# Second layer norm by rows, its operands turned by DMA instead of by TensorE

## The chip, the cores and the metric

One Trainium2 chip, one core of it. The time is the device time of the whole kernel in microseconds. TensorE does the matrix products, VectorE (DVE), ScalarE (ACT) and GpSimd (POOL) the elementwise work, and SyncE (SP) issues all the DMAs, on one queue.

## The reference

```
mod = (silu(c) @ wmod).reshape(4, 6, 1, 512)        # sa, ca, ga, sb, cb, gb
h = layernorm(x) * (1 + ca) + sa                     # x: 4 x 2048 x 512
x = x + ga * attn(h)                                 # decayed running sum, group norm, Wo
h = layernorm(x) * (1 + cb) + sb                     # the second layer norm
u = silu(h @ W1.T) * (h @ W3.T)                      # hidden width 2048
x = x + gb * (hadamard(u) @ W2.T)
```

(Cut: the attention-like part, and the clamping of ga and gb.) The Hadamard transform over the hidden width is folded into W2 ahead of time.

## The kernel before, in words

Tokens come in 16 tiles of 512 (T), four to a batch. Phase 1 does the first half of the reference tile by tile and writes each tile's x1 to DRAM; beside it the weights of the feed-forward part are prepared. Its last tiles also make the operands of the first pair. Phase 2 does the feed-forward part for **pairs** of tiles, NS = 8 pairs (`st`), each in two halves of the hidden width (`hb = 2 * st + half`). Every product is done on fp32 values split into a high and a low fp16 half, with three matmuls (high by high, high by low, low by high), and every block product is one of seven of Strassen's scheme (Winograd's form): seven products of sums stand for eight of blocks. The operands made of the layer norm are called B11, B21, B22 (blocks) and T1 to T4 (sums) and lie in `hop`: for each operand its high and low halves for two groups of 128 channels, channels on the partitions. Those of the weights are A11 to S4.

A half consists of eight **steps** (`hidden_step`, `it` 0 to 7), in each of which TensorE does seven products of six 128x512 matmuls (L1912, L1914, L1916), and of a **down projection** (`down`, seven products of 48 128x256 matmuls, L1988, L1990, L1991, by the names A11, A12, S1, S2, S3, A22, S4). The order within a step is A11, A12, then the fourth and (further down) the third product of the step before it, S2, S1, S3. Step 0 has neither a fourth nor a third. Each product waits for the elementwise work that frees its bank: the third product waits for `c22_done`, VectorE's addition at L1627, the S3 product of a step for `u2_copied`, a copy by ScalarE (L799 is the line of all its copies), the S2 product of the down projection for `q1_copied`, two such copies.

Each engine follows its own list in order and waits in it: whatever stands behind a waiting instruction waits too. The second layer norm of pair `st + 1` is computed while pair `st` runs. SyncE loads both x1 tiles in the first half (`xh`, L583), after the hidden weights' load of step 0 (L533), which waits for that half's first third product. VectorE normalises them at the end of the first half (`layer_norm2`, L1145 to L1156), with POOL's power L681 in between. In the second half TensorE transposes them in fp32 into banks, 8 groups of four (`ln2_transposes`, L1702): four in steps 1 to 4 and four within the down projection. ScalarE evicts them with scale and shift by channel (`modulate2`, L832), POOL forms the sums (`combine_h`), ScalarE and VectorE make the halves (`high_h`, `low_h`, L1438).

SyncE's list in a half: eight loads of hidden weights (896 KB, L533, three steps ahead of use, each waiting for a third product) and seven loads of down weights (512 KB, L557). Four buffers hold the down weights, so the first of the seven, the weights of the S3 product, waits for `q1_ready` (the A11 product's end), and so on.

## Time and profile before

| | |
|---|---|
| median of 3 runs | 2538.99 us (2538.76 to 2539.88) |
| profiled execution | 2539.5 us, its span 2537.7 us |
| TensorE (PE) busy | 2500.9 us, 99% of the span |
| VectorE (DVE) busy | 1821.1 us, 72% |
| ScalarE (ACT) busy | 1091.9 us, 43% |
| GpSimd (POOL) busy | 971.1 us, 38% |
| mean granted TensorE clock | 0.997 |

A busy TensorE is the union of its matmuls, which overlap in the rows: a 128x512 matmul is shown with 379 ns, and the next starts 216 ns after it. Times of a timeline count from the span's start.

### The profile page before, as it was taken

What the parts mean: (1) busy time and instruction counts of PE and PEld (TensorE: products, weight loads), DVE (VectorE), ACT (ScalarE), POOL (GpSimd) and SP (SyncE); (2) the same over time, 40 slices, a digit from 0 to 9 for tenths busy, and PEclk for the clock granted to TensorE, in tenths of its full rate; (3) what the DMA queues carried; (4) which work ended last, traced back from release to release, by engine and by line L of the source; (5) the groups of instructions that cost most, each with busy time, mean ns of one, the idle gap of its engine ahead of it and who ended that gap; (6) DMA issues with size and microseconds to landing.
All of it is one profiled execution on the core that took longest, in us unless ns stands there. A gap on an engine that the chain in (4) does not pass through costs nothing.

```text
span 2537.7 us, 37364 instructions
## 1 busy us (share of the span) xinstructions
PE 2500.9 (99%) x14384; PEld 1405.6 (55%) x14384; DVE 1821.1 (72%) x2254; ACT 1091.9 (43%) x1570; POOL 971.1 (38%) x692
## 2 busy tenths in 40 slices
PE   7999999999999999999999999999999999999999
PEld 2444444444444756657475665747566574756656
DVE  7888889978776676768567676756767675675655
ACT  3225535444465353444425344442534444253433
POOL 0113435346564344235234423523442352344323
PEclk9999999999999999999999999999999999999999
DMA  7353564646556325323532532353253235324321
GB/s 255 130 171 111 151 208 138 211 151 195 178 191 255 102 102 187 121 84 111 201 102 102 188 120 84 112 200 102 102 188 119 84 112 199 102 102 156 118 85 72
DMA packets 154520, 361.93 MB, mean 143 GB/s; under 512 B 56936, under 2 KB 72680, under 8 KB 146800
## 3 DMA queue, kind: packets, MB, share of 16 engines
q1 hardware_dynamic: 154352, 359.67, 41.8%
q8 instruction: 108, 1.77, 0.3%
q14 instruction: 60, 0.49, 0.1%
HBM read 287.26 MB, written 59.80 MB: 137 GB/s over the span
## 4 chain that ended last, share of the span: by engine, by line
PE 93%; POOL 3%; DMA 2%; issue 1%; DVE 1%; ACT 0%; SPq 0%; POOLq 0%; ACTq 0%; DVEq 0%
PE bank L1912 15%; PE bank L1914 15%; PE bank L1916 15%; PE bank L1991 8%; PE bank L1990 8%; PE bank L1988 8%; PE bank L1694 6%; PE bank L1696 6%; PE bank L1695 6%; PE bank L1871 1%; PE bank L1873 1%; PE bank L1872 1%; PE bank L1702 1%; POOL arena L739 1%; PE bank L1740 1%
## 5 line engine op out<-in xcount | busy, mean ns | idle before, releaser
L1912 PE MATMUL bank<-arena 128*128 128x512 f16 x1792 | 679.8, 379 | 0.7 <-ACT arena L799 0.7
L1914 PE MATMUL bank<-arena 128*128 128x512 f16 x1792 | 679.8, 379 | 0.0
L1916 PE MATMUL bank<-arena 128*128 128x512 f16 x1792 | 679.8, 379 | 0.0
L799 ACT ACTIVATE arena<-bank 128x512 f32<-128x512 f32 (+1 forms) x502 | 297.0, 596 | 861.2 <-PE bank L1916 696.7
L1988 PE MATMUL bank<-arena 128*128 128x256 f16 x1792 | 488.7, 273 | 0.0
L1991 PE MATMUL bank<-arena 128*128 128x256 f16 x1792 | 488.7, 273 | 0.0
L1990 PE MATMUL bank<-arena 128*128 128x256 f16 x1792 | 488.7, 273 | 0.0
L799 ACT ACTIVATE arena<-arena 128x512 f16<-128x512 f32 (+3 forms) x440 | 386.9, 923 | 126.6 <-POOL arena L770 39.8
L765 POOL TENSOR_TENSOR arena<-arena 128x512 f32<-128x512 f32 x64 | 95.1, 1485 | 608.8 <-DVE arena L1597 409.6
L1694 PE MATMUL bank<-arena 128*128 128x512 f16 x768 | 292.9, 381 | 7.2 <-DVE arena L1197 4.8
L1695 PE MATMUL bank<-arena 128*128 128x512 f16 x768 | 292.9, 381 | 0.0
L1696 PE MATMUL bank<-arena 128*128 128x512 f16 x768 | 292.8, 381 | 0.0
L1916 PEld LDWEIGHTS bank<-arena 128*128 128x128 f16 x1792 | 175.0, 98 | 211.7
L1912 PEld LDWEIGHTS bank<-arena 128*128 128x128 f16 x1792 | 175.0, 98 | 204.9 <-ACT arena L799 1.2
L1914 PEld LDWEIGHTS bank<-arena 128*128 128x128 f16 x1792 | 175.1, 98 | 203.5
L792 POOL TENSOR_TENSOR arena<-arena 128x512 f32<-128x512 f32 x128 | 160.8, 1269 | 133.0 <-DVE arena L1652 133.0
L1631 DVE TENSOR_TENSOR arena<-arena,bank 128x512 f32<-128x512 f32 x128 | 87.9, 687 | 151.7 <-PE bank L1916 151.7
L714 POOL TENSOR_TENSOR arena<-arena 128x512 f32<-128x512 f32 x64 | 88.1, 1382 | 278.4 <-DVE arena L1478 117.9
L1990 PEld LDWEIGHTS bank<-arena 128*128 128x128 f16 x1792 | 175.1, 98 | 25.8
L1988 PEld LDWEIGHTS bank<-arena 128*128 128x128 f16 x1792 | 175.0, 98 | 25.4
L1991 PEld LDWEIGHTS bank<-arena 128*128 128x128 f16 x1792 | 175.0, 98 | 20.6
L768 POOL TENSOR_TENSOR arena<-arena 128x512 f32<-128x512 f32 x64 | 87.5, 1367 | 253.2 <-DVE arena L1644 253.2
(170 smaller groups left out, 3554.4 us busy)
## 6 DMA issues: line engine op xcount, KB each, us to landing
arena<-w_scratch SPq DMA_DIRECT2D x128, 896.0 KB, 4.6
arena<-w_scratch SPq DMA_DIRECT2D x112, 512.0 KB, 3.5
arena<-x SPq DMA_DIRECT2D x32, 1024.0 KB, 5.9
arena<-x_scratch SPq DMA_DIRECT2D x30, 1024.0 KB, 6.9
x_scratch<-arena SPq DMA_DIRECT2D x16, 1024.0 KB, 3.9
w_scratch<-arena SPq DMA_DIRECT2D x8, 1792.0 KB, 8.8
arena<-w SPq DMA_DIRECT2D x8, 1024.0 KB, 4.9
arena<-w2t SPq DMA_DIRECT2D x8, 1024.0 KB, 7.7
```

The lines of the kernel that those rows point to most:

```text
L765: nc.gpsimd.tensor_tensor(s3, x, y, ALU.subtract).then_inc(s_done, 1)
L792: nc.gpsimd.tensor_tensor(channels(x1[u], tp, h), channels(x1[u], tp, h), two_chunks(act1[tp]), ALU.add).then_inc(y_done, 1)
L799: return nc.scalar.activation(dst, src, ACT.Copy, scale=scale)
L1694: nc.tensor.matmul(psum, a_hi, b_hi, start=(i == 0), stop=False)
L1695: nc.tensor.matmul(psum, a_hi, b_lo, start=False, stop=False)
L1696: last = nc.tensor.matmul(psum, a_lo, b_hi, start=False, stop=(i == len(pairs) - 1))
L1912: nc.tensor.matmul(psum[:, :], buf[:, kk, 2 * w, :], hop[:, h, 2 * kk, :], start=(first and kk == 0), stop=False, skip_group_check=True)
L1914: nc.tensor.matmul(psum[:, :], buf[:, kk, 2 * w, :], hop[:, h, 2 * kk + 1, :], start=False, stop=False, skip_group_check=True)
L1916: end = nc.tensor.matmul(psum[:, :], buf[:, kk, 2 * w + 1, :], hop[:, h, 2 * kk, :], start=False, stop=(last and kk == 1), skip_group_chec ...
L1988: nc.tensor.matmul(out_half, hi, w[:, :, q, 0, :], start=(first and q == 0 and tc == 0), stop=False, skip_group_check=True)
L1990: nc.tensor.matmul(out_half, hi, w[:, :, q, 1, :], start=False, stop=False, skip_group_check=True)
L1991: end = nc.tensor.matmul(out_half, lo, w[:, :, q, 0, :], start=False, stop=(last and q == PAIRS - 1), skip_group_check=True)
```

## The change

The second layer norm of pairs 1 to 7 is done by rows of tokens, in four **chunks** of 128 tokens of both tiles (`xc`, two buffers). For each chunk VectorE computes mean and variance, subtracts the mean and multiplies by a row of (1 + cb), broadcast to all partitions (`ab2`), and multiplies by the root's inverse and adds the row of sb; POOL takes the power and forms the four sums; ScalarE makes the high halves and VectorE the low ones, in `rows2`, tokens on the partitions. SyncE stores the chunk's 896 KB to DRAM (`h_dram`). When all four are stored, seven DMA transposes (512x512 fp16 each) fill `hop`, each after the last product of the pair that reads its operand. TensorE's 56 groups of transposes in pairs 1 to 7, ScalarE's evictions and the 1 MB loads of `xh` go. The rows of sb and 1 + cb are scaled by VectorE in phase 1 and go through DRAM too; ScalarE waits for that store before the loop of phase 1. The first pair is done as before.

```diff
...
-        xh = [place(49 + 8 * i, [P, TC, D]) for i in range(2)]
+        xc = [place(49 + 4 * i, [P, 2, D]) for i in range(2)]
+        ab2 = place(57, [P, 2, D])
+        rows2 = [place(65 + 7 * i, [P, 7, 2, 2 * P], F16) for i in range(2)]
...
+                        if t == TPB - 1:
+                            sp.wait_ge(rows_done, 3)
+                            sp.dma_start(rows2_dram, mod_rows[0:NB, SB * D:(CB + 1) * D]).then_inc(rows_out, 16)
...
+            def load_chunk(st, i):
+
+                g = TC * (st - 1) + i
+                if g >= 2:
+                    sp.wait_ge(chunk_lo[g % 2], 3 * (g // 2))
+                sp.dma_start(xc[g % 2], x1_dram[2 * st:2 * st + 2, :, D * i:D * (i + 1)].rearrange("u p d -> p u d")
+                             ).then_inc(xc_in[g % 2], 16)
+
+            def store_chunk(st, i):
+
+                g = TC * (st - 1) + i
+                sp.wait_ge(chunk_lo[g % 2], 3 * (g // 2 + 1))
+                if i == 0 and st > 1:
+                    for j in range(7):
+                        sp.wait_ge(hop_in[j], 16 * st)
+                sp.dma_start(h_dram[P * i:P * (i + 1)], rows2[g % 2].rearrange("p j k w -> p (j k w)")
+                             ).then_inc(chunk_out[g % 2], 16)
+
+            operand_used = {B11: p1_ready, B21: p2_ready, T2: p6_ready, T1: p7_ready, T3: p7_ready, T4: p4_ready, B22: p3_ready}
+
+            def turn(st, j):
+
+                if j == B11:
+                    for i in range(2):
+                        sp.wait_ge(chunk_out[i], 32 * st + 16)
+                sp.wait_ge(operand_used[j], HC * st)
+                at = T * STAGED.index(j)
+                sp.dma_start_transpose(hop[:, j], h_dram[:, at:at + T]).then_inc(hop_in[j], 16)
...
-                        if half == 0 and m == 0 and st < NS - 1:
-                            sp.wait_ge(t2_ready, 2 * KC * (st + 1))
-                            for i in range(2):
-                                sp.dma_start(xh[i].rearrange("p a b -> p (a b)"), x1_dram[2 * st + 2 + i]
-                                             ).then_inc(xh_in[i], 16)
+                        if half == 0 and m == 0 and more:
+                            load_chunk(st + 1, 0)
+                            load_chunk(st + 1, 1)
+                        if half == 0 and m == HALF - 1 and more:
+                            store_chunk(st + 1, 0)
+                            load_chunk(st + 1, 2)
+                        if half == 1 and m == 4 and more:
+                            store_chunk(st + 1, 2)
...
+                    if half == 1 and more:
+                        for j in (B11, B21, T2, T1, T3):
+                            turn(st + 1, j)
+                    for i, r in enumerate(range(7 * hb + 4, min(7 * hb + 11, 14 * NS))):
                         load_w2(r)
+                        if half == 1 and more and i < 2:
+                            turn(st + 1, (T4, B22)[i])
+                        if half == 0 and more and i == 5:
+                            store_chunk(st + 1, 1)
+                            load_chunk(st + 1, 3)
...
+            def chunk_power(st, i):
+
+                g = TC * (st - 1) + i
+                pool.wait_ge(ln2_var, 2 + g + 1)
+                nc.gpsimd.tensor_tensor(rstd[:, 2 * (g % 2):2 * (g % 2) + 2], var_eps[:, 2 * (g % 2):2 * (g % 2) + 2],
+                                        neg_half[:, 0:2], ALU.pow).then_inc(ln2_rstd, 1)
+
+            def chunk_sums(st, i):
+
+                g = TC * (st - 1) + i
+                pool.wait_ge(chunk_lo[g % 2], 3 * (g // 2) + 2)
+                (b11, b21), (b12, b22) = ([xc[g % 2][:, u, 256 * h:256 * (h + 1)] for h in range(2)] for u in range(2))
+                nc.gpsimd.tensor_tensor(b11, b12, b11, ALU.subtract).then_inc(h2_sum, 1)
+                pool.wait_ge(h2_sum, 8 + 4 * g + 1)
+                nc.gpsimd.tensor_tensor(b12, b22, b12, ALU.subtract).then_inc(h2_sum, 1)
+                pool.wait_ge(h2_sum, 8 + 4 * g + 2)
+                nc.gpsimd.tensor_tensor(b22, b22, b11, ALU.subtract).then_inc(h2_sum, 1)
+                pool.wait_ge(h2_sum, 8 + 4 * g + 3)
+                nc.gpsimd.tensor_tensor(b21, b21, b22, ALU.subtract).then_inc(h2_sum, 1)
...
+                        if more and half == 0 and it == 2:
+                            chunk_power(st + 1, 0)
+                        if more and half == 0 and it == 6:
+                            chunk_sums(st + 1, 0)
+                        if more and half == 1 and it in (2, 4):
+                            chunk_sums(st + 1, 1 + it // 2)
...
+            act.wait_ge(rows_out, 32)
             with act.Fori(1, 3) as b:
...
+            def chunk_high_blocks(st, i):
+
+                g = TC * (st - 1) + i
+                act.wait_ge(ln2_done, 2 * TC + 2 * (g + 1))
+                if g >= 2:
+                    act.wait_ge(chunk_out[g % 2], 16 * (g // 2 + 1))
+                else:
+                    act.wait_ge(h2_done, 4)
+                copy(rows2[g % 2][:, 0:2, :, 0:P], xc[g % 2][:, 0].rearrange("p (j k w) -> p j k w", j=2, k=2)
+                     ).then_inc(chunk_hi[g % 2], 1)
+                copy(rows2[g % 2][:, 2, :, 0:P], xc[g % 2][:, 1, 256:].rearrange("p (k w) -> p k w", k=2)
+                     ).then_inc(chunk_hi[g % 2], 1)
+
+            def chunk_high_sums(st, i):
+
+                g = TC * (st - 1) + i
+                act.wait_ge(h2_sum, 8 + 4 * (g + 1))
+                copy(rows2[g % 2][:, 3:7, :, 0:P], xc[g % 2].rearrange("p u (j k w) -> p (u j) k w", j=2, k=2)
+                     ).then_inc(chunk_hi[g % 2], 1)
+
+            def chunk_turn(st, half, it):
+
+                if half == 0 and it == 4:
+                    chunk_high_blocks(st, 0)
+                if half == 0 and it == 7:
+                    chunk_high_sums(st, 0)
+                if half == 1 and it == 0:
+                    chunk_high_blocks(st, 2)
+                if half == 1 and it == 2:
+                    chunk_high_sums(st, 2)
+                if half == 1 and it == 3:
+                    chunk_high_blocks(st, 3)
+                if half == 1 and it == 5:
+                    chunk_high_sums(st, 3)
...
+                    if half == 0 and more:
+                        chunk_high_blocks(st + 1, 1)
                     for tp in range(2):
                         act.wait_ge(q1_ready, 2 * hb + tp + 1)
                         copy(up0[tp], chain_b[tp][:, :]).then_inc(q1_copied, 1)
...
+            def chunk_statistics2(st, i):
+
+                g = TC * (st - 1) + i
+                dve.wait_ge(xc_in[g % 2], 16 * (g // 2 + 2))
+                for u in range(2):
+                    done(nc.vector.bn_stats(stats[:, 6 * u:6 * u + 6], xc[g % 2][:, u, :]))
+                at = 4 * (g % 2)
+                for u in range(2):
+                    done(nc.vector.bn_aggr(mv[:, at + 2 * u:at + 2 * u + 2], stats[:, 6 * u:6 * u + 6]))
+                nc.vector.tensor_scalar(var_eps[:, 2 * (g % 2):2 * (g % 2) + 2],
+                                        mv[:, at:at + 4].rearrange("p (u s) -> p u s", s=2)[:, :, 1], EPS, None, ALU.add
+                                        ).then_inc(ln2_var, 1)
+                dve.wait_ge(rows_in, 16 * (NB - 1) + 16 * (st // 2 + 1))
+                for u in range(2):
+                    nc.vector.scalar_tensor_tensor(out=xc[g % 2][:, u, :], in0=xc[g % 2][:, u, :],
+                                                   scalar=mv[:, at + 2 * u:at + 2 * u + 1], in1=ab2[:, 1],
+                                                   op0=ALU.subtract, op1=ALU.mult).then_inc(chunk_scaled, 1)
+
+            def chunk_normalise(st, i):
+
+                g = TC * (st - 1) + i
+                dve.wait_ge(ln2_rstd, 2 + g + 1)
+                for u in range(2):
+                    dve.wait_ge(chunk_scaled, 2 * g + u + 1)
+                    nc.vector.scalar_tensor_tensor(out=xc[g % 2][:, u, :], in0=xc[g % 2][:, u, :],
+                                                   scalar=rstd[:, 2 * (g % 2) + u:2 * (g % 2) + u + 1], in1=ab2[:, 0],
+                                                   op0=ALU.mult, op1=ALU.add).then_inc(ln2_done, 1)
...
+            def chunk_turn(st, half, it):
+
+                if half == 0 and it == 1:
+                    chunk_statistics2(st, 0)
+                if half == 0 and it == 3:
+                    chunk_normalise(st, 0)
+                if half == 0 and it == 5:
+                    chunk_low_blocks(st, 0)
+                if half == 0 and it == 7:
+                    chunk_low_sums(st, 0)
+                if half == 1 and it == 0:
+                    chunk_statistics2(st, 3)
+                if half == 1 and it == 1:
+                    chunk_low_blocks(st, 2)
+                if half == 1 and it == 2:
+                    chunk_normalise(st, 3)
+                if half == 1 and it == 3:
+                    chunk_low_sums(st, 2)
+                if half == 1 and it == 4:
+                    chunk_low_blocks(st, 3)
+                if half == 1 and it == 6:
+                    chunk_low_sums(st, 3)
 
...
+                                for v in (SB, CB):
+                                    row = mod_rows[0:NB, v * D:(v + 1) * D]
+                                    nc.vector.tensor_scalar(row, row, float(v == CB), scale[0:NB, S_H2:S_H2 + 1], ALU.add, ALU.mult
+                                                            ).then_inc(rows_done, 1)
...
+                        chunk_statistics2(st + 1, 1)
+                        chunk_normalise(st + 1, 1)
...
-                    ln2_transposes(st, 0, j, 5 + j % 2)
...
-                    ln2_transposes(st + 1, 1, 0, 1)
...
+                if turned:
+                    pe.wait_ge(hop_in[B11], 8 * hb + 16)
...
```

The statistics of chunk 0 now stand on VectorE in step 1 of the first half, in every pair but the last. Here from the second pair, where the list ran straight on from the multiplication of step 1 (L1644) to the addition L1627:

```order
693 L1627 TENSOR_TENSOR arena<-arena,bank 128x512 [waits u3_copied]
694 L1631 TENSOR_TENSOR arena<-arena,bank 128x512 [waits p2_ready,p1_copied]
695 L1597 TENSOR_TENSOR arena<-arena 128x2x512 [waits hid_hi]
696 L1604 TENSOR_TENSOR arena<-arena 128x512 [waits hid_hi]
697 L1637 SCALAR_TENSOR_TENSOR arena<-arena 128x512 [waits sig0_done,c11_done]
```

and now, where L1813, L1817, L1827 and L1830 are the lines L1627, L1631, L1641 and L1644 of before:

```order
766 L1827 TENSOR_TENSOR arena<-arena,bank 128x512 [waits p3_ready,u2_copied]
767 L1830 SCALAR_TENSOR_TENSOR arena<-arena 128x512 [waits c12_done,sig1_done]
768 L1551 BN_STATS arena<-arena 128x6 [waits xc_in0]
769 L1551 BN_STATS arena<-arena 128x6 [waits dve_step]
770 L1554 BN_AGGR arena<-arena 128x2 [waits dve_step] x2
771 L1555 TENSOR_SCALAR arena<-arena 128x2 [waits dve_step]
772 L1560 SCALAR_TENSOR_TENSOR arena<-arena 128x512 [waits rows_in]
773 L1560 SCALAR_TENSOR_TENSOR arena<-arena 128x512
774 L1813 TENSOR_TENSOR arena<-arena,bank 128x512 [waits u3_copied]
```

Six entries came in between, and the first waits for the chunk's load.

ScalarE at the end of a first half, before:

```order
583 L799 ACTIVATE arena<-arena 128x512 [waits hid0_done]
584 L799 ACTIVATE arena<-arena 128x512 [waits hid1_done]
585 L799 ACTIVATE arena<-arena 128x2x512 [waits s_done] x2
586 L799 ACTIVATE arena<-bank 128x512 [waits q1_ready] x2
587 L799 ACTIVATE arena<-bank 128x512 [waits q6_ready] x2
```

and now (L890 is L799 of before):

```order
588 L890 ACTIVATE arena<-arena 128x512 [waits hid1_done]
589 L890 ACTIVATE arena<-arena 128x2x512 [waits s_done] x2
590 L890 ACTIVATE arena<-arena 128x4x128 [waits chunk_out1,ln2_done]
591 L890 ACTIVATE arena<-arena 128x2x128
592 L890 ACTIVATE arena<-bank 128x512 [waits q1_ready] x2
593 L890 ACTIVATE arena<-bank 128x512 [waits q6_ready] x2
```

Two copies of chunk 1 came in ahead of the two that wait for `q1_ready`.

SyncE in the down projection of a second half, before:

```order
178 L533 DMA arena<-w_scratch 128x3584 [waits p3_ready] x8
179 L557 DMA arena<-w_scratch 128x2048 [waits q1_ready]
180 L557 DMA arena<-w_scratch 128x2048 [waits q2_ready]
181 L557 DMA arena<-w_scratch 128x2048 [waits q5_ready]
182 L557 DMA arena<-w_scratch 128x2048 [waits q6_ready]
```

and now (L545 and L569 are L533 and L557 of before):

```order
184 L545 DMA arena<-w_scratch 128x3584 [waits p3_ready] x3
185 L598 DMA h_scratch<-arena 128x3584 [waits chunk_lo1]
186 L610 DMA_TRANSPOSE arena<-h_scratch 128x4x512 [waits p1_ready,chunk_out1,chunk_out0]
187 L610 DMA_TRANSPOSE arena<-h_scratch 128x4x512 [waits p2_ready]
188 L610 DMA_TRANSPOSE arena<-h_scratch 128x4x512 [waits p6_ready]
189 L610 DMA_TRANSPOSE arena<-h_scratch 128x4x512 [waits p7_ready] x2
190 L569 DMA arena<-w_scratch 128x2048 [waits q1_ready]
191 L610 DMA_TRANSPOSE arena<-h_scratch 128x4x512 [waits p4_ready]
192 L569 DMA arena<-w_scratch 128x2048 [waits q2_ready]
193 L610 DMA_TRANSPOSE arena<-h_scratch 128x4x512 [waits p3_ready]
```

The last chunk's store and five transposes came in between the last load of hidden weights and the load of the S3 weights.

## Rows read from the trace of the kernel before

**Rows 1.** The page, the chain that ended last, share of the span by engine:

```profile
PE 93%; POOL 3%; DMA 2%; issue 1%; DVE 1%; ACT 0%; SPq 0%; POOLq 0%; ACTq 0%; DVEq 0%
```

**Rows 2.** Waits of TensorE: releaser, us in total, times, longest:

```profile
PE bank L1768 <- DVE arena L1551: 2.0, 1, 2.0
PE bank L1912 <- ACT arena L799: 0.7, 1, 0.7
```

**Rows 3.** The chain in order of time (start, us, piece), transposes of two pairs:

```profile
2060.70 0.87 PE bank L1702 x8
2282.59 0.87 PE bank L1702 x8
```

**Rows 4.** One row scaling of phase 1 (duration ns min/median/max):

```profile
L1534 DVE TENSOR_SCALAR arena<-arena x1: 464/464/464, 54.0 to 54.0; 4x512 f32<-4x512 f32 x1
```

**Rows 5.** Timeline around step 1 of a first half; landings of L583, two pairs:

```profile
2105.91 0.91 SPq L583 DMA_DIRECT2D arena<-x_scratch  x2
...
DMA to landing us min/median/max: 9.8/10.8/11.8
...
DMA to landing us min/median/max: 6.7/8.3/9.9
...
2107.47 0.69 DVE L1627 TENSOR_TENSOR arena<-arena,bank 128x512 f32<-128x512 f32 x1 [0.31 <-ACT arena L799]
...
2114.68 0.69 DVE L1641 TENSOR_TENSOR arena<-arena,bank 128x512 f32<-128x512 f32 x1 [2.41 <-PE bank L1916]
```

**Rows 6.** Timeline of the down projection of that first half, several engines:

```profile
2161.03 0.27 PE L1988 MATMUL bank<-arena 128*128 128x256 f16 x1
...
2176.39 2.46 DVE L1145 BATCH_NORM_STATS2 arena<-arena 128x6 f32<-128x512 f32 x4
...
2179.67 1.02 POOL L681 TENSOR_TENSOR arena<-arena 128x4 f32<-128x4 f32 x1 [5.55 <-DVE arena L1151]
...
2182.16 0.60 ACT L799 ACTIVATE arena<-bank 128x512 f32<-128x512 f32 x1 [4.64 <-PE bank L1991]
2184.78 0.60 ACT L799 ACTIVATE arena<-bank 128x512 f32<-128x512 f32 x1 [2.02 <-PE bank L1991]
...
2189.42 0.75 DVE L1652 SCALAR_TENSOR_TENSOR arena<-arena 128x512 f32<-128x512 f32 x1
```

**Rows 7.** Timeline of an odd step: POOL's first sum, two copies by ScalarE:

```profile
2116.31 1.27 POOL L768 TENSOR_TENSOR arena<-arena 128x512 f32<-128x512 f32 x1 [7.75 <-DVE arena L1644]
...
2121.09 0.60 ACT L799 ACTIVATE arena<-bank 128x512 f32<-128x512 f32 x1
2124.97 0.60 ACT L799 ACTIVATE arena<-bank 128x512 f32<-128x512 f32 x1 [3.29 <-PE bank L1916]
```

**Rows 8.** DMA issues: count, KB each, median us from issue to landing:

```profile
arena<-w_scratch SPq DMA_DIRECT2D x128, 896.0 KB, 4.6
arena<-w_scratch SPq DMA_DIRECT2D x112, 512.0 KB, 3.5
...
x_scratch<-arena SPq DMA_DIRECT2D x16, 1024.0 KB, 3.9
```

**Rows 9.** Timeline, start of a second half's down projection and the load in it:

```profile
2271.98 0.27 PE L1988 MATMUL bank<-arena 128*128 128x256 f16 x1
...
2278.69 0.33 SPq L533 DMA_DIRECT2D arena<-w_scratch  x1
```

**Rows 10.** The DMA transposes of phase 1, 1 MB each: queue held, ns; landing:

```profile
L472 SPq DMA_TRANSPOSE arena<-arena x12: 4885/7339/11273, 172.6 to 642.8; - x12
...
DMA to landing us min/median/max: 6.7/9.7/13.3
```

**Rows 11.** TensorE after its longest idling at full clock; stretch with its clock (1.00: full):

```profile
36.24 0.60 PE L1694 MATMUL bank<-arena 128*128 128x512 f16 x1 [4.84 <-DVE arena L1197]
...
40.84 0.38 PE L1696 MATMUL bank<-arena 128*128 128x512 f16 x1
...
36.00:38.00 2.00, 1.76 (x5) 0.66 (x6) 1.66 (x11) 2.00 (x2) 0.00 (x0) 0.50 0.90 224
```

141 lines of the change are left out of this document (77 added, 64 removed).

## The prediction

> **What bounds the kernel now.** I read the chain of work that ended last first: TensorE holds 93% of it [rows 1], so only time taken from TensorE, or stalls given to it, can move the end. Second, what TensorE itself waited for: over the whole span it lists 2.0 us at the group-norm sums and 0.7 us in the feed-forward part, and larger ones only in the first tens of microseconds [rows 2]. The reader is to see that no wait of the feed-forward part is worth anything now. Third, the period of one pair of tiles: the same eight transposes stand on the chain at 2060.70 and at 2282.59 [rows 3], 221.9 us apart, and TensorE is dense in between. Everything else sits beside it with a few microseconds of slack, and the rest of the work is to find where the changed order eats that slack. The profiled execution took 2539.5 us (span 2537.7), 0.5 us above the median of 2538.99; the sum is made against 2539.5.
>
> **1. What goes: the transposes of seven pairs.** Eight transposes take 0.87 us on the chain [rows 3]. A pair has 8 groups of four, seven pairs have 56 groups, and 56 x 0.435 = **-24.4 us**. They are back to back with the products around them, so all of it leaves the chain. ScalarE's eight evictions per pair go too; they were beside it. That is the whole possible gain.
>
> **2. Two more row scalings ahead of the group-norm sums.** They come on VectorE right ahead of the work that TensorE already waits 2.0 us for [rows 2]. One such scaling of 4x512 took 0.464 us [rows 4]: 2 x 0.46 = **+0.9 us**. ScalarE's new wait for the rows' store delays its next copy by some 6 us, but that copy is not wanted by TensorE until later than that, and I count nothing; uncovered it would cost a few us, once.
>
> **3. Chunk 0 of the next pair, on VectorE in step 1 of the first half.** SyncE issues the load where it issued the two tile loads before, at 2105.91, which is after the third product of step 0 [rows 5]. The first of these 1 MB loads landed 9.8 us later, in a pair in which the gate rows are loaded too, and 6.7 us later in one without [rows 5]. Half the bytes behind the same weight load: I take 7.9 and 5.6 us. VectorE now reaches the statistics right after its step 1 work (about 2107.2, just ahead of the addition at 2107.47 [rows 5]) and waits in order until 2113.8. The statistics and two multiplications take 3.5 us: statistics of four 512-columns to POOL's power took 2179.67 - 2176.39 = 3.3 us, so 1.9 to 2.0 for two that wait for each other, and 0.75 each for the multiplications [rows 6]. Only then comes the addition that was at 2107.47; it ends at 2118.0. TensorE's third product of step 1 waits for it; that product ended before the addition at 2114.68 [rows 5], so it was to start at 2113.3. That is 4.8 us, and behind it stand four ScalarE operations (silu, copy, silu, copy, the copy out of a bank 0.60 [rows 7], 2.6 in all) against 1.3 us of product: 1.3 us more. Stall 6.1 us in the pairs 0, 2, 4, 6 and 3.8 in 1, 3, 5: **+36 us**. Bounds: 1.5 us a pair if the load lands in 3.5 us like a 512 KB weight load [rows 8], 8 if it takes the full 9.8.
>
> **4. Chunk 1 at the end of the first half, on ScalarE.** Two copies of chunk 1 stand ahead of the two copies that the S2 products of the down projection wait for, and they wait for VectorE's statistics and normalisation of chunk 1. VectorE reaches these at 2176.39; 1.9 + 1.5 (multiplications, POOL's power of 1.02 beside them) + 1.5 (scale and shift) = 4.9, so 2181.3; two copies 1.0, and the wanted copy 0.6: 2182.9. TensorE wanted it when S2 began. The copies after the two halves of S2 start at 2182.16 and 2184.78, 2.62 apart [rows 6], so S2 began at 2179.4. Stall 3.5 us, 7 x 3.5 = **+25 us**. Bounds 1.5 (short statistics) to 6, since chunk 0's last subtraction, in step 7, waits for ScalarE and may push this chain by 2 us.
>
> **5. POOL's sums of chunk 3, in step 4 of the second half.** They wait for VectorE's low blocks of chunk 3 (1.1 us), then four dependent operations of 256 columns, 3.0 us by halving POOL's 1.27 for 512 [rows 7]. With some overlap, POOL's next sums come 3.9 us late. In an odd step these start at 2116.31, ScalarE's copies of them hold the one copy that ends at 2121.69, and the product that needs it began at 2123.5 (it ended before the copy at 2124.97, 1.3 us long) [rows 7]: slack 1.8. Stall 2.1 us, **+15 us**; bounds 0 and 30.
>
> **6. The transposing DMAs and the weight load behind them.** In the second half the five first ones stand on SyncE ahead of the load of the S3 weights, which was its own entry before. The down projection starts at 2271.98 and the hidden weights' load is issued at 2278.69 [rows 9], +6.7. The store of chunk 3 follows and lands at about +14.0: 4.6 for the load, and a 1 MB store takes 3.9 alone [rows 8]. Only then may the first transpose start. No transpose out of DRAM is in this trace. The nearest rows are the twelve out of SBUF in the first phase: the quickest 1 MB held the queue 4.885 us and landed after 6.7 [rows 10], so half of it 2.44 and 5 of them 12.2. I take the quickest, since the queue has little else here. Then the weights, 3.5 us to landing [rows 8]: +29.7. S3 begins, from the first half's down projection without transposes (2161.03 to 2184.7 [rows 6]), at +23.6. Stall 6.1 us, **+43 us**. Bounds: nothing, if a transpose runs like a plain load (1.2 us for 512 KB, half of the 2.4 between the two 1 MB landings of rows 5), and 12 us a pair with the median hold of all twelve, 7.339 / 2.
>
> A rule speaks against this term. The rows show 1 MB in 4.885 us at the least [rows 10]. The Trainium skill (Advanced Engine Details and Errata, X-Bar Transpose (TRN2)) says that on this chip transposing DMAs are as fast as regular ones. By that rule the five would be over before S3 needs its weights, and this term and the next would be nothing; the trace's SBUF row does not agree with it.
>
> **7. The clock after an idle TensorE.** After 4.84 us of idling the granted clock was 0.50 from 36 to 38 us, the lower of the two levels, 1.2 GHz. The eleven products from 36.24 to 40.84 [rows 11] took 4.6 us; at 2.4 GHz 512 columns are 0.213 us each, 2.3 in all. So 2.3 us were lost. I count it for the stall of part 6 only: 7 x 2.3 = **+16 us**; the stall of part 3 comes close in four pairs and could add 9.
>
> **Sum:** 2539.5 - 24.4 + 0.9 + 36 + 25 + 15 + 43 + 16 = **2651 us**.
>
> What stays at nothing: VectorE's two passes per column instead of one, some 6 us more a pair, since it idles between steps; the extra 3.5 MB written and read, since nobody waits for those outside part 6; POOL's shorter powers. If VectorE's cover were gone these would be 40 us.
>
> **The rivals.**
> - *Transposes out of DRAM at the plain rate.* The fifth is over before S3 wants its weights, so parts 6 and 7 vanish: 2592 us. For it: the source is in DRAM and its rows hold 1 KB in one piece. Against it: the SBUF rows, at half the plain rate [rows 10]. This is where the rule named in part 6 would put the time.
> - *The other side: chunk 0 lands in time.* If it lands within 3 us of its issue, VectorE is through before TensorE's third product of step 1; with that slack in parts 4 and 5 and fast transposes, only parts 1 and 2 stand: 2539.5 - 24.4 + 0.9 = 2516 us. It decides at a total of 3.4 us of stall a pair (23.5 / 7); below that the change is faster. For it: TensorE has no waits now. Against: the issue stands behind the same event, and 6.7 is the quickest landing of rows 5.
> - *A slower transpose*, 3.67 us each: +12.2 instead of 6.1 us in part 6: 2694 us.
> - *The order's waits are mostly covered but the transposes bite:* parts 3 to 5 at their lower bounds (about 3 us a pair), 6 and 7 as summed: 2597 us; with 6 halved, 2560.
> - *Stalls that balance the gain*: 2535 to 2545.
>
> **How the numbers follow.** Chances: the forecast, all four waits (2620 to 2695), 0.45; plain-rate transposes (2575 to 2620) 0.23; covered order waits (2545 to 2575) 0.10; balance 0.05; faster 0.12; above 2695 0.05. The range 2545 to 2695 takes in the first three, 0.78. A measurement of this kernel can tell about 0.2%, 5 us. Faster 0.12, same 0.05, slower 0.83.
>
> **What would show it.** In the changed profile: TensorE's transposes down from 320 to 96; a TensorE wait at the third product for VectorE's addition, once a pair, 3 to 5 us; one at the S2 product for ScalarE, about 3.5 us; one at S3 for SyncE's load, about 6 us, with the granted clock at 0.5 behind it; a pair's period near 238 us instead of 221.9. If the hold of SyncE per transpose is below 1.5 us, part 6 is wrong. If VectorE's first statistics does not wait for its load, part 3 is wrong. If the period is 218.4, all of it is.

## The result and the profile after

The changed kernel takes 2716.66 us (median of 4 runs, 2713.28 to 2723.77), the kernel before 2538.88 us beside it: ratio 1.0702, 95% interval 1.069 to 1.0715. The forecast was 2651 us, range 2545 to 2695: slower as forecast, but by 178 us where 112 were forecast. The profiled execution took 2715.3 us.

The page of the changed kernel: span, busy time of TensorE, the chain by engine (it answers to [rows 1]), and its groups of hidden and down products:

```profile
span 2713.5 us, 37183 instructions
...
PE 2536.8 (93%) x14160; PEld 1402.6 (52%) x14160; DVE 1855.4 (68%) x2382; ACT 1058.2 (39%) x1570; POOL 989.2 (36%) x762
...
PE 77%; DMA 6%; DVE 5%; POOL 4%; SPq 3%; ACT 2%; issue 2%; POOLq 0%; DVEq 0%; ACTq 0%
...
L2104 PE MATMUL bank<-arena 128*128 128x512 f16 x1792 | 687.9, 384 | 48.7 <-DVE arena L1813 31.7
...
L2187 PE MATMUL bank<-arena 128*128 128x256 f16 x1792 | 504.2, 281 | 92.9 <-DMA arena<-w_scratch 57.5
```

The chain is no longer TensorE's: 93% of it before, 77% now. L2104, L2106 and L2108 are the hidden products (L1912, L1914, L1916 before), L2187, L2189 and L2190 the down products, L890 the copies by ScalarE, L1813 the addition that the third product waits for. TensorE's waits in the feed-forward part, 0.7 us before [rows 2], are now (releaser, us in total, times, longest):

```profile
PE bank L2187 <- DMA arena<-w_scratch: 57.5, 7, 9.0
PE bank L2187 <- ACT arena L890: 35.4, 7, 5.1
PE bank L2104 <- DVE arena L1813: 31.7, 7, 7.4
PE bank L2104 <- ACT arena L890: 17.0, 8, 2.3
```

These are the four waits of parts 6, 4, 3 and 5, each once in each of the seven pairs (the last line has one of 0.9 us besides), 141.6 us in all. Most of the rest is the clock. The mean granted clock fell from 0.997 to 0.967, and the stretches right behind the four kinds of stall show it (us of the stretch, its length, busy time and count of each engine, then the granted clock, the DMA share and GB/s):

```profile
2092.30:2096.00 3.70, 3.65 (x18) 2.59 (x19) 3.60 (x5) 0.49 (x1) 1.40 (x2) 0.50 0.00 0
2096.00:2100.00 4.00, 4.00 (x34) 3.44 (x33) 3.86 (x8) 0.60 (x2) 1.67 (x2) 0.89 0.01 4
2168.40:2172.00 3.60, 3.52 (x9) 1.33 (x10) 2.46 (x5) 0.80 (x3) 0.00 (x0) 0.53 0.93 307
2220.90:2226.00 5.10, 5.05 (x24) 3.63 (x25) 0.00 (x0) 0.00 (x0) 0.00 (x0) 0.50 1.12 261
2226.00:2231.00 5.00, 5.00 (x46) 4.37 (x43) 2.65 (x4) 1.19 (x2) 1.27 (x1) 0.94 0.81 258
2266.40:2270.90 4.50, 4.50 (x11) 1.59 (x12) 3.37 (x5) 2.27 (x4) 0.03 (x1) 0.50 0.18 29
```

The stretches at 2092, 2168, 2221 and 2266 begin as TensorE comes out of waits of 5.06 (part 4), 2.30 (part 5), 7.63 (part 6) and 4.82 us (part 3). In each the clock is at its lower level, 1.2 GHz, for all or nearly all of it: 24 down-projection matmuls in 5.1 us at 2221, 46 in the 5.0 us behind them. Not every short wait was followed by it. Behind the seven waits of part 5 the lower clock came in four pairs and not in three, of which this is one (TensorE came out of a wait of 2.30 us at 1186.09):

```profile
1186.10:1189.10 3.00, 3.00 (x14) 1.37 (x15) 2.81 (x5) 1.51 (x3) 0.00 (x0) 1.00 0.89 282
```

**The account.** Without the transposes the span before would be 2537.7 - 24.4 = 2513.3 us (run 6 below measures the 24.4, to about 4 us either way). The span after is 200.2 us above that. TensorE's waits in the feed-forward part explain 140.9 of it (141.6 less the 0.7 of before), and 59.3 are left for the lower clock. A second reading, straight from the granted clock, agrees: TensorE is busy for 124.4 us of the changed kernel's span while the granted clock is 0.50, and for 11.4 us before. At half speed half of that is lost, 62.2 and 5.7 us, so 56.5 us more. Below, "the rest" of a run is what its span has over 2513.3 once its feed-forward waits (over the 0.7 of before) are taken off. It comes from one profile per run.

**One pair, part 6.** SyncE's rows around the down projection, which began at 2189.61:

```profile
2196.69 0.44 SPq L598 DMA_DIRECT2D h_scratch<-arena  x1
2204.78 12.13 SPq L610 DMA_TRANSPOSE arena<-h_scratch  x5
2216.96 0.58 SPq L569 DMA_DIRECT2D arena<-w_scratch  x1
...
DMA to landing us min/median/max: 8.0/8.0/8.0
...
DMA to landing us min/median/max: 3.9/3.9/3.9
```

The store of chunk 3 lands 8.0 us after its issue, the five transposes hold SyncE 12.13 us, the S3 weights land 3.9 us after theirs, at 2220.9, and TensorE resumes at 2220.95.

### The profile page after: what moved, and what is told of

Its sections match the earlier page's. It is cut to its first block, busy times and chain, and to the rows that moved or that the text cites. A ratio compares the mean times of both kernels' runs of the same rounds, so it can differ in the third digit from the quotient of the medians.

```text
span 2713.5 us, 37183 instructions
## 1 busy us (share of the span) xinstructions
PE 2536.8 (93%) x14160; PEld 1402.6 (52%) x14160; DVE 1855.4 (68%) x2382; ACT 1058.2 (39%) x1570; POOL 989.2 (36%) x762
## 4 chain that ended last, share of the span: by engine, by line
PE 77%; DMA 6%; DVE 5%; POOL 4%; SPq 3%; ACT 2%; issue 2%; POOLq 0%; DVEq 0%; ACTq 0%
PE bank L2104 13%; PE bank L2106 13%; PE bank L2108 13%; PE bank L1886 6%; PE bank L1888 6%; PE bank L1887 6%; PE bank L2187 5%; PE bank L2189 5%; PE bank L2190 5%; SPq L610 3%; DMA h_scratch<-arena 2%; DMA arena<-x_scratch 2%; PE bank L2063 2%; PE bank L2064 2%; PE bank L2065 2%
## 5 line engine op out<-in xcount | busy, mean ns | idle before, releaser
L2104 PE MATMUL bank<-arena 128*128 128x512 f16 x1792 | 687.9, 384 | 48.7 <-DVE arena L1813 31.7
L2106 PE MATMUL bank<-arena 128*128 128x512 f16 x1792 | 687.9, 384 | 0.0
L2108 PE MATMUL bank<-arena 128*128 128x512 f16 x1792 | 686.8, 383 | 0.0
L890 ACT ACTIVATE arena<-bank 128x512 f32<-128x512 f32 (+1 forms) x502 | 296.5, 595 | 931.9 <-PE bank L2108 650.8
L2187 PE MATMUL bank<-arena 128*128 128x256 f16 x1792 | 504.2, 281 | 92.9 <-DMA arena<-w_scratch 57.5
L2189 PE MATMUL bank<-arena 128*128 128x256 f16 x1792 | 503.8, 281 | 0.0
L2190 PE MATMUL bank<-arena 128*128 128x256 f16 x1792 | 503.4, 281 | 0.0
L890 ACT ACTIVATE arena<-arena 128x512 f16<-128x512 f32 (+5 forms) x496 | 398.4, 841 | 203.8 <-POOL arena L835 77.2
L830 POOL TENSOR_TENSOR arena<-arena 128x512 f32<-128x512 f32 x64 | 97.0, 1516 | 619.3 <-DVE arena L1785 448.9
L2104 PEld LDWEIGHTS bank<-arena 128*128 128x128 f16 x1792 | 176.8, 99 | 267.4 <-DVE arena L1813 35.2
L883 POOL TENSOR_TENSOR arena<-arena 128x512 f32<-128x512 f32 x128 | 170.9, 1337 | 326.1 <-DVE arena L1838 326.1
L2108 PEld LDWEIGHTS bank<-arena 128*128 128x128 f16 x1792 | 177.2, 99 | 216.9 <-issue 9.5
L2106 PEld LDWEIGHTS bank<-arena 128*128 128x128 f16 x1792 | 176.9, 99 | 208.3 <-issue 6.7
L2187 PEld LDWEIGHTS bank<-arena 128*128 128x128 f16 x1792 | 180.9, 101 | 127.1 <-issue 59.2
L2189 PEld LDWEIGHTS bank<-arena 128*128 128x128 f16 x1792 | 180.8, 101 | 30.4
L2190 PEld LDWEIGHTS bank<-arena 128*128 128x128 f16 x1792 | 181.0, 101 | 25.8
L779 POOL TENSOR_TENSOR arena<-arena 128x512 f32<-128x512 f32 x64 | 88.1, 1382 | 283.0 <-DVE arena L1662 109.1
L1817 DVE TENSOR_TENSOR arena<-arena,bank 128x512 f32<-128x512 f32 x128 | 87.8, 686 | 116.2 <-PE bank L2108 116.2
L1823 DVE SCALAR_TENSOR_TENSOR arena<-arena 128x512 f32<-128x512 f32 x128 | 147.7, 1154 | 22.7 <-ACT arena L1171 22.7
```

Source lines behind the costliest of these rows:

```text
L883: nc.gpsimd.tensor_tensor(channels(x1[u], tp, h), channels(x1[u], tp, h), two_chunks(act1[tp]), ALU.add).then_inc(y_done, 1)
L890: return nc.scalar.activation(dst, src, ACT.Copy, scale=scale)
L1823: nc.vector.scalar_tensor_tensor(out=x, in0=x, scalar=un_up, in1=act0, op0=ALU.mult, op1=ALU.mult).then_inc(hid0_done, 1)
L2104: nc.tensor.matmul(psum[:, :], buf[:, kk, 2 * w, :], hop[:, h, 2 * kk, :], start=(first and kk == 0), stop=False, skip_group_check=True)
L2106: nc.tensor.matmul(psum[:, :], buf[:, kk, 2 * w, :], hop[:, h, 2 * kk + 1, :], start=False, stop=False, skip_group_check=True)
L2108: end = nc.tensor.matmul(psum[:, :], buf[:, kk, 2 * w + 1, :], hop[:, h, 2 * kk, :], start=False, stop=(last and kk == 1), skip_group_chec ...
```

## The experiments

All runs are against the kernel before on the same chip, 2538.4 to 2539.8 us. The forecast names one suspect per wait, so each is taken away alone, and the three larger ones are then left alone.

**1. All four waits at once.** SyncE loads chunks 0 and 1 at the start of the pair; the transposes go between the down weights' loads; ScalarE's copies of chunk 1 go behind the copies for S2; chunk 3's sums come a step later on POOL, ScalarE and VectorE.

```diff
+                if more:
+                    load_chunk(st + 1, 0)
+                    load_chunk(st + 1, 1)
...
-                        if half == 0 and m == 0 and more:
-                            load_chunk(st + 1, 0)
-                            load_chunk(st + 1, 1)
...
-                        for j in (B11, B21, T2, T1, T3):
-                            turn(st + 1, j)
+                        turn(st + 1, B11)
...
-                        if half == 1 and more and i < 2:
-                            turn(st + 1, (T4, B22)[i])
+                        if half == 1 and more and i < 3:
+                            for j in ((B21, T2), (T1, T3), (T4, B22))[i]:
+                                turn(st + 1, j)
...
-                        if more and half == 1 and it in (2, 4):
-                            chunk_sums(st + 1, 1 + it // 2)
+                        if more and half == 1 and it in (2, 5):
+                            chunk_sums(st + 1, 2 + it // 5)
...
-                    if half == 0 and more:
-                        chunk_high_blocks(st + 1, 1)
                     for tp in range(2):
                         act.wait_ge(q1_ready, 2 * hb + tp + 1)
                         copy(up0[tp], chain_b[tp][:, :]).then_inc(q1_copied, 1)
+                    if half == 0 and more:
+                        chunk_high_blocks(st + 1, 1)
```

> The changed kernel with four moves at once: the loads of chunks 0 and 1 at the pair's start, ScalarE's two copies of chunk 1 behind the two copies for S2, two transposes between each of the loads of down weights instead of five ahead of them, POOL's sums of chunk 3 one step later (with their halves). The same arithmetic, the same bytes. Theory (four waits of TensorE a pair, each followed by the lower clock, make the whole loss): no wait over 1 us is left in the feed-forward part, the granted clock stays at 1.00, and the time is 2539 - 24 + 1 = 2516 us. Rival (the 7 MB a pair that go through DRAM, or the longer queue, slow the kernel wherever the orders stand): it stays above 2600 us.

Measured: 2533.56 us, ratio 0.9976 (0.9967 to 0.9986), span 2531.6. The four edits are worth 183 us (2716.7 - 2533.6); one wait is left in part:

```profile
L2104 PE MATMUL bank<-arena 128*128 128x512 f16 x1792 | 679.2, 379 | 2.4 <-DVE arena L1813 1.0 <-ACT arena L890 0.9 <-DMA arena<-w_scratch 0.6
...
L2187 PE MATMUL bank<-arena 128*128 128x256 f16 x1792 | 489.2, 273 | 11.9 <-DMA arena<-w_scratch 11.8
```

Every operation of the change is still there; it was the order that cost. 14.3 us of waits stay, most of them for down weights behind two transposes at a time; the rest is 4.7 us.

**2 to 5. One wait taken away at a time.** Each is the changed kernel with one part of the diff above: the two loads of chunks at the pair's start; ScalarE's copies behind those for S2; the transposes between the weights' loads; chunk 3's sums a step later.

> Only the loads of chunks 0 and 1 are moved, from behind the hidden weights' load of step 0 to the pair's start. Theory: TensorE's wait for VectorE at the third product (31.7 us in seven) goes, with the copy's wait behind it (about 1.3 a pair) and the lower clock after it (3 us a pair): about -60 us, 2657 us. Rival (VectorE is simply too full in steps 1 and 2, with 3.5 us more work there): the wait stays, within 10 us of 2717.

> Only ScalarE's two copies of chunk 1 are moved behind the two copies that S2 waits for. Theory: the wait of 35.4 us in seven at S2 goes and 2.5 us of lower clock a pair with it: about -50 us, 2665 us. Rival (the copies for S2 are late by VectorE's tail, not by the order on ScalarE): under 15 us gained.

> Only SyncE's order at the end of a second half is changed: one transpose, S3's weights, two, the next weights, two, the next, two. Theory: the wait for the weights of S3 (57.5 us in seven) goes, and 4 to 5 us of lower clock a pair with it: about -90 us, 2627 us; the last transposes land by about 36 us after the down projection's start and nothing waits for them. Rival (the transposes fill the DMA engines, so the weights come late or a transposed operand does): a wait of 3 us or more a pair appears at another load or at step 0, and less than half is gained.

> The changed kernel, with only POOL's sums of chunk 3 one step later (and ScalarE's and VectorE's next turns of that chunk one step later with them). The changed kernel waits 17.0 us for ScalarE's copies in the second half, 2.3 us in each of seven pairs and once outside. Theory (this is part 5 of the forecast, and each wait also costs time at the lower clock behind it): the 17.0 us go, and about 1.7 us of lower clock a pair with them: 2716.7 - 16 - 12 = 2689 us. Rival 1, only the wait goes and nothing of the clock: 2701 us. Rival 2, the sums in a later step make ScalarE or VectorE late at another place, the store of chunk 3 is later and the wait for the S3 weights grows by as much: 2717 us.

Measured, with the four waits (S3 weights, copies for S2, third product, chunk 3's sums) and the rest, in us:

| run | time, ratio (interval) | the four waits | rest |
|---|---|---|---|
| changed kernel | 2716.7 | 57.5, 35.4, 31.7, 17.0 | 59.3 |
| 2, loads early | 2665.7, 1.0499 (1.0478 to 1.052) | 58.7, 35.4, 1.0, 17.0 | 36.7 |
| 3, copies later | 2661.2, 1.0482 (1.0461 to 1.0503) | 62.0, 0, 33.1, 17.4 | 32.9 |
| 4, transposes between | 2662.1, 1.0485 (1.0464 to 1.0506) | 11.4, 35.4, 38.3, 16.6 | 46.6 |
| 5, chunk 3's sums later | 2692.1, 1.0602 (1.0586 to 1.0618) | 60.0, 35.4, 33.3, 0.9 | 51.1 |

Three edits remove their own wait and leave the others within 5 us; run 4 removes most of its own. Runs 2, 3 and 5 save more than the wait they remove: the loads 51 us for 30.7 of wait, the copies 55 for 35.4, chunk 3's sums 24.6 for 16.1. That surplus is the clock, and it comes with the waits that the forecast gave none. Run 4 missed its expectation by 35 us: 11.4 us of the wait stayed and the wait for chunk 0 grew to 38.3; its rest fell by only 13.

**6. The transposes' price.** In the kernel before, each group of the pairs 1 to 7 is issued twice.

```diff
                 tile, c = ln2_source(st, kk, j)
+                if st > 0:
+                    transposes(bank, tile, c)
                 transposes(bank, tile, c).then_inc(t2_ready, 1)
```

> The kernel before, in which TensorE issues each of the 56 groups of four transposes of the pairs 1 to 7 twice. It prices part 1 of the forecast directly. Theory: all of a group's time is on the chain, 56 x 0.435 = 24.4 us more: 2539.0 + 24.4 = 2563 us. Rival, the transposes lie partly beside something else (the matmuls around them wait for data or weights anyway), so half of it: 2551 us; then the changed kernel could have gained only 12 us.

Measured: 2563.29 us, ratio 1.0098 (1.0082 to 1.0113), so 24.4 us more than the 2538.9 beside it. The interval allows 21 to 29 us. TensorE's busy time grew by 24.6 us (2500.9 to 2525.5), and the chain of this run has the doubled pieces at twice the 0.87 us of [rows 3]:

```profile
2077.99 1.75 PE bank L1702 x16
```

Part 1 holds, and with it the base of the account above.

**7, 10 and 11. One wait left alone.** If each wait brings its own lower clock, it must do so with the other three gone. Run 7 is run 1 with SyncE's transposes back where the change has them. Runs 10 and 11 start from run 8 (below, 2527.7 us, without the four waits) and put back the copies of chunk 1 ahead of those for S2, or the loads of chunks 0 and 1 behind the first weight load.

> The changed kernel with the loads, ScalarE's copies and POOL's sums moved as in the run that moved all, but SyncE's order as the change has it: five transposes ahead of the S3 weights. So of the four waits only that of part 6 is left. It sizes that wait and the clock behind it with nothing else in the way. The sum without any wait is 2516. By the measured wait and the forecast's clock term: 2516 + 57.5 + 16 = 2590 us. If the lower clock stretches seen behind this wait in the changed kernel (about 10 us long, that is 5 us lost a time, some of it in the idling itself) are all its own: 2516 + 57.5 + 36 = 2609 us. By the sizes of the forecast: 2516 + 43 + 16 = 2575 us.

> The run with the transposes spread (2527.7 us), with ScalarE's two copies of chunk 1 ahead of its copies for S2 again, as the change has them: of the four waits only that of part 4. It asks whether the lower clock comes behind this wait alone. In the changed kernel the wait is 35.4 us in seven pairs, and putting the order right gave 55 us there. New theory, each wait carries its own lower clock: 2527.7 + 35.4 + 27 = 2590 us. The forecast's view, that only the stall at the S3 weights brings it: 2527.7 + 35.4 = 2563 us. If the lower clock needs two waits near to each other, also 2563.

> The run with the transposes spread (2527.7 us), with the loads of chunks 0 and 1 behind the first weight load of the pair again, as the change has them: of the four waits only that of part 3. In the changed kernel this wait is 31.7 us (31.0 to 38 in the other runs), and putting it right gave 51 us. New theory, its own lower clock comes with it: 2527.7 + 32 + 20 = 2580 us. The forecast's view, no lower clock behind it: 2560 us.

| only this wait | time, ratio (interval) | its wait | all feed-forward waits | rest |
|---|---|---|---|---|
| S3 weights | 2590.1, 1.0200 (1.0185 to 1.0216) | 55.8 | 57.6 | 18.0 |
| copies for S2 | 2579.7, 1.0156 (1.0137 to 1.0175) | 35.4 | 45.1 | 20.8 |
| third product | 2583.4, 1.0168 (1.0152 to 1.0183) | 51.6 | 51.6 | 19.0 |

The lines of TensorE for the S3 weights alone, and for the copies alone:

```profile
L2104 PE MATMUL bank<-arena 128*128 128x512 f16 x1792 | 679.3, 379 | 1.8 <-DVE arena L1813 1.0 <-ACT arena L890 0.9
...
L2187 PE MATMUL bank<-arena 128*128 128x256 f16 x1792 | 495.5, 276 | 55.8 <-DMA arena<-w_scratch 55.8
```

```profile
L2104 PE MATMUL bank<-arena 128*128 128x512 f16 x1792 | 679.2, 379 | 9.7 <-DMA arena<-w_scratch 7.8 <-DVE arena L1813 1.0 <-ACT arena L890 0.9
...
L2187 PE MATMUL bank<-arena 128*128 128x256 f16 x1792 | 495.7, 277 | 35.4 <-ACT arena L890 35.4
```

and for the third product's wait alone:

```profile
L2104 PE MATMUL bank<-arena 128*128 128x512 f16 x1792 | 685.6, 383 | 51.6 <-DVE arena L1813 51.6
...
L2187 PE MATMUL bank<-arena 128*128 128x256 f16 x1792 | 488.5, 273 | 0.0
```

The products slow down only where the stall is: the down products (276 to 277 ns against 273) behind a stall in the down projection, the hidden products (383 against 379) behind one in a step. All three rests are 18 to 21 us, some 3 of it already there without the stalls (3.0 in run 8): 2.1 to 2.5 us for each of seven stalls, whether it lasts 5.1 us or 8. The granted clock itself gives nearly one size for all three. Behind 500 us, where these stalls lie, half of TensorE's busy time at the lower clock is 17.8 us (S3 weights), 18.5 (copies) and 17.3 (third product), and 2.8 in run 8: 2.1 to 2.2 us a stall. The view that only the S3 stall brings the lower clock is refuted by runs 10 and 11. The third product's own wait was 51.6 us here where 32 was expected. That is 2.8 us more in a pair than in the changed kernel. From the issue of chunk 0's load to VectorE's first statistic it is 10.2 us here (mean of the seven pairs, 8.8 to 11.7) and 7.9 in the changed kernel (6.3 to 10.8), which is 2.3 of the 2.8. Ahead of that load SyncE issues two 1 MB loads of x1 tiles; in one pair they went out 2.1 us ahead of it here (1687.11 and 1689.17) and 5.4 us ahead in the changed kernel (1760.76 and 1766.20). That this makes the load slower was not tried.

**8 and 12. Better orders.** Run 8 is run 1 with `((B21,), (T2,), (T1, T3, T4, B22))[i]` for the transposes between the loads. Run 12 is run 8 with the load of chunk 1 alone put back:

```diff
                 if more:
                     load_chunk(st + 1, 0)
-                    load_chunk(st + 1, 1)
...
+                        if half == 0 and m == 0 and more:
+                            load_chunk(st + 1, 1)
```

> The run that moved all, with the transposes spread better on SyncE: B11, weights, B21, weights, T2, weights, then the other four. In the run that moved all, TensorE still waited 11.8 us in all for weight loads that stood behind two transposes at a time, with 3 us of lower clock. Theory: these waits go, 2533.6 - 11.8 - 3 = 2519 us. Rival: the third load is late by the store of chunk 3 and not by the transposes, and the wait stays: 2533 us. Should a gain be seen against the kernel before, part 1 is what stands behind it.

> The run with the transposes spread (2527.7 us), with the load of chunk 1 alone behind the first weight load, chunk 0 staying ahead. In that run TensorE still waited 4.5 us in three pairs for the first hidden weights, whose load was issued behind 1 MB each of chunk 0, chunk 1 and of two tiles, and landed 11.8 us later; and 2.9 us for VectorE. Theory: 1 MB less ahead of it brings it 2.5 us earlier and those 4.5 us go, with a little of lower clock: 2527.7 - 4.5 - 1.5 = 2522 us. Rival: the wait for the last store of the pair before sets it: 2528 us.

Measured: 2527.68 us, 0.9959 (0.9945 to 0.9973), and 2520.63 us, 0.9919 (0.9905 to 0.9933). In run 8 the down weights' wait is gone as expected, but 4.5 us of a new wait for hidden weights came up and the copies' and additions' waits grew by 2.7, so 6 of the 15 us hoped for were had. Run 12 removes most of that. Its feed-forward lines:

```profile
L2105 PE MATMUL bank<-arena 128*128 128x512 f16 x1792 | 679.5, 379 | 4.7 <-DMA arena<-w_scratch 2.8 <-DVE arena L1814 1.0 <-ACT arena L891 0.9
...
L2188 PE MATMUL bank<-arena 128*128 128x256 f16 x1792 | 488.5, 273 | 0.0
```

Its span of 2518.8 is 5.5 us above 2513.3: 4.0 of waits, 1.5 of rest. So of part 1's 24.4 us this version keeps 19, and it is the fastest of all kernels here.

**9. Plain loads in the transposes' place.** The seven DMAs read the same 512 KB from the same rows without turning them, so the operands of the second layer norm are other numbers.

```diff
-                sp.dma_start_transpose(hop[:, j], h_dram[:, at:at + T]).then_inc(hop_in[j], 16)
+                sp.dma_start(hop[:, j], h_dram[:, at:at + T].rearrange("(c p) w -> p c w", p=P)).then_inc(hop_in[j], 16)
```

> The changed kernel, in which the seven transposing DMAs a pair are seven plain loads of the same 512 KB from the same rows, so the operands of the second layer norm stand untransposed in place: the output is that of another computation, the work of every engine is the same. It tests the rival that a transposing DMA runs at the plain rate, and what of part 6 is the transposing. In the changed kernel a transposing DMA holds SyncE 2.4 us at the median and TensorE waits 8.2 us a pair for the weights behind five of them. If a plain load holds SyncE 1.2 us (half of the 2.4 us between two 1 MB landings), the wait falls by 6.1 us a pair to 2.1: 2716.7 - 43 - some 10 of lower clock = 2664 us. If it holds SyncE 0.6 us (as a weight load's row does) and the queue takes them side by side, the wait goes: 2716.7 - 57.5 - 15 = 2644 us. If the store before the transposes sets the wait and not the transposes: 2710 us.

Measured: 2682.14 us, ratio 1.0564 (1.0546 to 1.0582). The wait for the S3 weights is 26.4 us where it was 57.5, the others stay (35.5, 31.0, 17.5); the rest is 56.2. SyncE in the pair that answers to the one shown above:

```profile
2182.08 2.76 SPq L610 DMA_DIRECT2D arena<-h_scratch  x5
2184.88 1.20 SPq L569 DMA_DIRECT2D arena<-w_scratch  x1
...
DMA to landing us min/median/max: 9.5/9.5/9.5
```

and all 49 transposing DMAs of the changed kernel (duration ns, then landing):

```profile
L610 SPq DMA_TRANSPOSE arena<-h_scratch x49: 1965/2412/4230, 976.0 to 2470.8; - x49
...
DMA to landing us min/median/max: 4.4/5.0/6.6
```

Plain loads hold SyncE 0.55 us each and not 2.4, but the weights behind them then take 9.5 us to land and not 3.9. From the first of the five to the weights' landing it is 12.3 us (2182.08 to 2194.4), against 16.1 with transposes (2204.78 to 2220.9). So the turning costs 3.8 us in this pair; over the seven the wait fell by 31.1 us, 4.4 a pair. The 26.4 us that stay are not the turning's; how they divide between the bytes and the store ahead was not tried. My three values all missed: 2682 lies between the one in which the store sets the wait (2710) and the one with 1.2 us a load (2664).

The rule weighed in part 6, of the Trainium skill (Advanced Engine Details and Errata, X-Bar Transpose (TRN2)), that transposing DMAs are as fast as regular ones, does not agree with these traces: a transpose takes 2.41 us for 512 KB, 217 GB/s, and six DMAs of 512 KB, five of them transposing, take 3.8 us longer than six plain ones. Even at the plain rate the wait would not have gone.

## Why the prediction missed its range

**Part 1 is right**: 24.4 us forecast, 24.4 measured (run 6, between 21 and 29).

**Part 2** counted 0.9 us; the group-norm wait it was to lengthen is 1.5 us where it was 2.0 [rows 2]. In the other runs it lies between 0.3 us (run 6, without the change) and 3.3 (run 7), so a cost of 0.9 can't be told from it.

**Part 3 has the mechanism right; its sum is near by luck.** In pair 6 the load landed 8.1 us after its issue (7.9 taken), and VectorE's rows are as forecast:

```profile
2262.37 1.42 DVE L1551 BATCH_NORM_STATS2 arena<-arena 128x6 f32<-128x512 f32 x2 [6.91 <-DMA arena<-x_scratch]
...
2265.66 0.68 DVE L1813 TENSOR_TENSOR arena<-arena,bank 128x512 f32<-128x512 f32 x1
```

From the landing to the addition it is 3.3 us (3.5 forecast), and TensorE waited 4.82 (4.8). But the 1.3 us for ScalarE's operations behind it did not come, except for 0.9 us in one pair. In pair 0 the wait was 7.4 us, since the load took 10.8; in the odd pairs it was 2.9 to 4.4 where 2.5 was forecast ahead of the tail, since their loads took 6.3 to 7.8 us and not 5.6. The two errors nearly cancel: the sum is 31.7 for 36.

**Part 4 is under-sized: 5.1 us a pair, not 3.5.** From the start of chunk 1's statistics to the wanted copy it is 6.2 us (2086.13 to the copies' end at about 2092.3), 6.5 forecast. What moved is the start: 17.3 us after the down projection's (2068.82), against 15.4 before ([rows 6], 2161.03 and 2176.39). I had named the cause in the bounds and not counted it. In step 7 VectorE waits for ScalarE's copy of chunk 0's sums and subtracts them, ahead of the addition, which so comes 2.9 us after the down projection's start; before, it came 0.8 us after (2161.03 and 2161.86). Now, and then the kernel before:

```profile
2070.60 1.23 DVE L1590 TENSOR_TENSOR arena<-arena 128x1024 f16<-128x1024 f32 x1 [1.22 <-ACT arena L890]
2071.74 0.68 DVE L1813 TENSOR_TENSOR arena<-arena,bank 128x512 f32<-128x512 f32 x1
```

```profile
2161.86 0.69 DVE L1627 TENSOR_TENSOR arena<-arena,bank 128x512 f32<-128x512 f32 x1 [0.31 <-ACT arena L799]
```

The measured wait lies within its bounds (1.5 to 6). That this step is the cause was read from the trace and not tried.

**Part 5 is right**: 2.3 us a pair, 2.1 forecast; moving the sums took the wait away (run 5).

**Part 6 is right in the transposes and under-sized beside them.** Five transposes took 12.13 us, 12.2 forecast. The store, issued 7.1 us after the down projection's start, landed at +15.1, not +14.0. The forecast's own terms, 6.7 + 4.6 + 3.9, add up to 15.2, so the 14.0 did not follow from its rows. The weights landed at +31.3, not +29.7. That pair's wait is 7.6 us, the mean of the seven 8.2; 57.5 us for 43 over the seven pairs.

**Part 7 is the step that failed: it charged the lower clock to one of the four stalls.** It counted the lower clock "for the stall of part 6 only", 16 us, with 9 more possible for part 3. The rest is 59.3 us. Its size for the S3 stall was right (18.0 us with that wait alone, 15 without the 3 that are there anyway). Missing were the stalls of part 4 (20.8 alone, so 17.8), of part 3 (19.0 alone, so 16) and even those of 2.3 us (8 us, the fall of the rest in run 5). The four make 57 of the 59.3. I had priced only what lasts longer than the 4.84 us of [rows 11]. The trace of before held a shorter one that I had not read: in its timeline TensorE comes out of a wait of 4.05 us, and the stretches behind it are at the lower clock:

```profile
544.61 5.37 PE L1740 MATMUL bank<-arena 128*128 128x512 f32 x8 [4.05 <-DMA arena<-w2t]
...
545.00:547.00 2.00, 2.00 (x5) 0.89 (x4) 0.54 (x1) 0.69 (x1) 0.00 (x0) 0.74 1.16 296
547.00:549.00 2.00, 2.00 (x4) 0.84 (x3) 0.96 (x2) 0.91 (x2) 0.00 (x0) 0.50 1.26 287
```

Part 3's wait was put at 4.8 us in four pairs, above this row, so its 9 us had to be counted. For the shorter ones (2.5 us in the other pairs, 3.5 in part 4) no row said that they would go without it, and they were put at nothing without a reason. At 2.3 us behind each of the fourteen it would have been 32 us more (an estimate from [rows 11]).

In sum: 2651, + 22.6 for waits (141.6 against 119), + 43.3 for the clock, - 0.9 for part 2 and - 0.7 for the wait of before that went makes 2715.3, the time of the profiled execution. Either miss alone would have left the time inside the range (2651 + 22.6 = 2674, 2651 + 43.3 = 2694); together they left it. The range's upper end of 2695 held part 6 at its slower transpose, but no case in which the waits all came with a clock term each: 119 of waits with 60 of clock would have been 2695 already.

Of the rivals, *the other side* (2516 us) is what the re-ordered kernel of run 12 comes to, 2520.6; with the order as it is, all four waits were there. *The transposes at the plain rate* did not occur, and would not have given its 2592: with plain loads 26.4 us of the wait stayed (run 9). *A slower transpose* did not occur either: five took 12.13 us. *Covered waits* and *balance* fall with the four waits in the profile. The sign of a pair's period near 238 us was short as the sum was: it is 247.7 us from one stall of part 4 to the next (2092.36 to 2340.09).

## What to carry to other kernels

In a kernel where TensorE is the bound and dense, price every new stall twice: its length, and what the lower clock costs behind it (here some 2.1 to 2.5 us behind stalls of 5 to 8 us, about 1.2 on average behind those of 2.3). By these sizes, several waits in different places are dearer than one as long as their sum. Where a change moves work off the critical engine, its gain is only had once each new entry of an in-order queue stands behind what that engine waits for next; here re-ordering the entries of four places was worth 196 us, and the moved work 24.

## What the runs showed of the hardware that I had not expected

- The granted clock was low already behind a TensorE wait of 2.30 us (at 2168.48, stretch 2168.40 to 2172.00: 0.53), but only behind four of seven such waits; behind 1186.09 it was 1.00. Behind all seven waits of 5.1 us, and all seven of 7.2 to 9.0 us, it was low.
- The lower clock costs nearly the same behind seven stalls of 5.1 us (20.8 us of rest) and behind seven of 8 us (18.0 us): 2.2 and 2.1 us a stall by the granted clock.
- Five plain 512 KB loads free SyncE in 2.76 us, where five transposing ones hold it 12.13, but the load behind them lands 9.5 us after its issue instead of 3.9: what the queue gains at the issue is in part lost again in the landing.
